# Gated cross-attention with eight experts on one core: idle products on TensorE, a regrouped head, moved routing, y in quarters

## What was changed

GpSimd computes the negated mean of each normalising (one more small operation) and adds it where the mean was subtracted. The first pair is normalised on VectorE and its third part is cut there too. The fills of the stack's padding move behind the first statistics. The loads of the fourth x and third mask are issued among the first. The steps of the routing of group 0 are placed later, each group gets its own semaphore, and the first transposed weights are taken in the last step, as the second expert tile changes places with other work. Of the last chunk's y, four quarters are scaled, turned (into four banks), added and stored one by one. TensorE executes 9 products that nothing reads at the start, 3 in the first projection and 9 before the first scores. Some work behind the attention is placed one tile later.

```diff
             def scale1(k):
                 pool.tensor_scalar(var1[:], mv1[:, k % 2, :, 1], EPS, None, ALU.add).then_inc(s_var1, 1)
-                pool.wait_ge(s_var1, k + 1)
+                pool.tensor_scalar(nmean1[:], mv1[:, k % 2, :, 0], -1.0, None, ALU.mult).then_inc(s_var1, 1)
+                pool.wait_ge(s_var1, 2 * k + 2)
                 pool.tensor_tensor(rstd1[:], var1[:], half[:], ALU.pow).then_inc(s_rstd1, 1)
...
+        def normalise1(eng, k):
...
+                eng.tensor_scalar(xn[:, i, :], xin[:, k % XIN_RING, i, 0:D], nmean1[:, i:i + 1], rstd1[:, i:i + 1],
+                                  ALU.add, ALU.mult).then_inc(s_xn, 1)
...
@@ sync
             load_x(2)
+            load_x(3)
+            load_mask(2)
...
-                if j < -1 and 3 <= j + 5 < PAIRS:
-                    load_x(j + 5)
...
-            store_result(CHUNKS - 1)
+            for t in range(CHUNK // P):
+                b = B - CHUNK // P + t
+                sp.wait_ge(s_result, CHUNKS + t)
+                sp.dma_start(out[b * P:(b + 1) * P, :], x1[:, b, :]).then_inc(s_out, 16)
@@ gpsimd
-                    normalise1(j + 4)
+                    if j + 4:
+                        normalise1(pool, j + 4)
...
-                if pair_exists(j + 3):
+                if pair_exists(j + 3) and j + 3:
                     cut_qk2(j + 3)
@@ scalar, last step
-                    copy_weights(0, qk_bank)
                     route_exp(1)
...
-                    copy_z3(1)
+                    copy_weights(0, qk_bank)
...
+                    act_e.activation(unused[:], half[:, 0:1], ACT.Silu)
                     copy_attn_t(6)
-                    act_e.activation(unused[:], half[:, 0:1], ACT.Silu)
+                    copy_z3(1)
...
-            copy_y(CHUNKS - 1)
+            for t in range(CHUNK // P):
+                act_e.activation(y_t[:, t * P:(t + 1) * P], y_bank[(CHUNKS - 1) % 2][:, t * P:(t + 1) * P], ACT.Copy,
+                                 scale=tanh_g[:, 1:2]).then_inc(s_y_sb, 1)
@@ vector
-                if j == FIRST_STEP:
-                    pad_k(0)
-                    pad_k(1)
...
                 if j == FIRST_STEP:
+                    normalise1(dve, 0)
+                if j == FIRST_STEP + 1:
+                    pad_k(0)
                     dve.wait_ge(s_first, N_FIRST)
...
                 if j == FIRST_STEP + 2:
+                    pad_k(1)
                     pad_k(2)
...
+                if j == LAST_STEP:
+                    route(1, 0, 1)
+                    route(0, 10, 16)
                 if pair_exists(j - 2):
                     residual(j - 2)
...
-                if j == 6:
-                    route(0, 8, 14)
...
                 if j == 6:
-                    route(0, 15, 22)
+                    route(0, 2, 9)
                 if j == LAST_STEP:
+                    route(0, 17, 22)
                     gate(0)
...
-                if j == 5:
-                    route(0, 2, 7)
...
-            finish(CHUNKS - 1)
+            for t in range(CHUNK // P):
+                dve.wait_ge(s_y_t, CHUNKS + t)
+                x1_t = x1[:, B - CHUNK // P + t, :]
+                dve.tensor_tensor(x1_t, last_bank[t][:, 0:D], x1_t, ALU.add).then_inc(s_result, 1)
@@ tensor
+            def keep_busy(n):
+                for k in range(n):
+                    pe.matmul(prob_banks[:, k % 2, :], busy[:, 0:P], busy[:], start=True, stop=True,
+                              skip_group_check=True)
+            pe.wait_ge(s_busy, 1)
+            keep_busy(9)
             pe.wait_ge(s_first, N_FIRST)
...
                 if k == 0:
+                    keep_busy(3)
                     turn_xn(0)
...
                 if j == -1:
                     pe.wait_ge(s_ident, 1)
+                    keep_busy(9)
...
                 if j == LAST_STEP:
-                    layer1(1)
+                    turn_weights(0, qk_bank)
...
+                if j == LAST_STEP:
+                    layer1(1)
...
-                if j == 6:
-                    turn_weights(0, qk_bank)
```

More of the change, by code:

```diff
@@ L79, in build @@
         y_bank = [value_bank, out_bank]
+        last_bank = [value_bank[:, :], z1_bank[0], z3_bank[0], z1_bank[1]]
         w_sb = sb("w_sb", [P, 4 * D])
@@ L94, in build @@
         half = sb("half", [P, 2])
+        busy = sb("busy", [P, CHUNK], BF16)
         unused = sb("unused", [P, 1])
@@ L108, in build @@
         rstd1 = sb("rstd1", [P, 2])
+        nmean1 = sb("nmean1", [P, 2])
         xn = sb("xn", [P, 2, D])
@@ L125, in build @@
         rstd2 = sb("rstd2", [P, 2])
+        nmean2 = sb("nmean2", [P, 2])
         xn2 = sb("xn2", [P, 2, D])
@@ L159, in build @@
         s_half = sem("s_half")
+        s_busy = sem("s_busy")
         s_pad_k = sem("s_pad_k")
@@ L222, in build @@
         s_logit_sb = sem("s_logit_sb")
-        s_route = sem("s_route")
+        s_route = sems("s_route", len(ROUTED))
         s_route_exp = sem("s_route_exp")
@@ L304, in products @@
             src = scratch[k % 2, 0:2 * apart_qk].rearrange("(w r) x -> r w x", w=2)[0:n * DK, :, heads]
[L305 to L310, removed]
+            row = 64 * g + {3: 0, 2: 1, 1: 1 + 4 * DK}[n]
+            rows_n = slice(row, row + 2 * n * DK - 1, 2)
             return stack[rows_n, k % STACK_RING, :, half].rearrange("r w h t -> r w (h t)"), src
@@ L320, in fill_first @@
                     eng.dma_start(dst, src).then_inc(done, 16)
+        def normalise1(eng, k):
+            eng.wait_ge(s_rstd1, k + 1)
+            need(eng, s_xn_t, k)
+            for i in range(2):
+                eng.tensor_scalar(xn[:, i, :], xin[:, k % XIN_RING, i, 0:D], nmean1[:, i:i + 1], rstd1[:, i:i + 1],
+                                  ALU.add, ALU.mult).then_inc(s_xn, 1)
         block = ctx.enter_context(nc.Block())
@@ L399, in _ @@
                     swap_mask(j + 3)
-                if j < -1 and 3 <= j + 5 < PAIRS:
-                    load_x(j + 5)
-                if 2 <= j + 5 < PAIRS:
+                if 3 <= j + 5 < PAIRS:
                     load_mask(j + 5)
@@ L438, in _ @@
                         store_result(c - 1)
-            store_result(CHUNKS - 1)
-            sp.wait_ge(s_out, 16 * CHUNKS)
+            for t in range(CHUNK // P):
+                b = B - CHUNK // P + t
+                sp.wait_ge(s_result, CHUNKS + t)
+                sp.dma_start(out[b * P:(b + 1) * P, :], x1[:, b, :]).then_inc(s_out, 16)
+            sp.wait_ge(s_out, 16 * (CHUNKS - 1 + CHUNK // P))
         @block.gpsimd
@@ L464, in cut_qk2 @@
             def cut_qk2(k):
[L465 to L473, removed]
+                pool.wait_ge(s_part1, k + 2)
+                pool.tensor_tensor(qk_parts[:, k % 2, 2:4], qk_rest[:], qk_parts[:, k % 2, 1:5:3], ALU.subtract)\
+                    .then_inc(s_parts, 1)
             def scale2(k):
@@ L478, in scale2 @@
                 pool.tensor_scalar(var2[:], mv2[:, k % 2, :, 1], EPS, None, ALU.add).then_inc(s_var2, 1)
-                pool.wait_ge(s_var2, k + 1)
+                pool.tensor_scalar(nmean2[:], mv2[:, k % 2, :, 0], -1.0, None, ALU.mult).then_inc(s_var2, 1)
+                pool.wait_ge(s_var2, 2 * k + 2)
                 pool.tensor_tensor(rstd2[:], var2[:], half[:], ALU.pow).then_inc(s_rstd2, 1)
@@ L485, in normalise2 @@
                 for i in range(2):
-                    pool.tensor_scalar(xn2[:, i, :], x1[:, 2 * k + i, :], mv2[:, k % 2, i, 0:1], rstd2[:, i:i + 1],
-                                       ALU.subtract, ALU.mult).then_inc(s_xn2, 1)
+                    pool.tensor_scalar(xn2[:, i, :], x1[:, 2 * k + i, :], nmean2[:, i:i + 1], rstd2[:, i:i + 1],
+                                       ALU.add, ALU.mult).then_inc(s_xn2, 1)
             def cut_x(k):
@@ L565, in behind_attention @@
                         normalise2(k)
-                for k, at in (5, 6), (6, 10), (7, 14):
+                for k, at in (5, 6), (6, 11), (7, 15):
                     if n == at:
@@ L582, in copy_xn_t, with cut_qk0 @@
                 act_e.activation(xn_t[:], in_bank[:, 0:2 * P], ACT.Copy).then_inc(s_xn_t_sb, 1)
-            def cut_qk0(k):
+            def cut_qk0(k, ws=(1, 0)):
                 need(act_e, s_scratch[k % 2], stored(k - 2) if k >= 2 else 0)
-                for w in (1, 0):
+                for w in ws:
                     act_e.wait_ge(s_qk, 2 * k + 2 - w if k == 0 else 2 * k + 2)
@@ L645, in route_exp @@
                 n = ROUTED[group]
-                act_e.wait_ge(s_route, ROUTE_STEPS * group + 2)
+                act_e.wait_ge(s_route[group], 2)
                 act_e.activation(r_a[:, n], r_a[:, n], ACT.Exp).then_inc(s_route_exp, 1)
@@ L686, in _ @@
                 if j == FIRST_STEP + 1:
+                    cut_qk0(0, (1,))
                     copy_xn_t(0)
-                    cut_qk0(0)
+                    cut_qk0(0, (0,))
                 elif pair_exists(j + 3):
@@ L750, in behind_attention @@
                     copy_attn_t(7)
-                if n == 9:
```

(45 more changed lines are left out.)

## The computation

```python
# x, ctx: (16, 128, 128), 16 heads of 8, mask (16, 1, 128, 128); both gates are scalars
x = x + tanh(g_xattn) * xattn(layernorm(x), ctx, ctx, mask)
x = x + tanh(g_ffn) * ffn(layernorm(x))

def xattn(q, k, v, mask):
    q, k, v = heads(q @ w_q.T + b_q), heads(k @ w_k.T + b_k), heads(v @ w_v.T + b_v)
    s = where(mask == 0, -1e9, q @ k.T / sqrt(8))
    return merge(softmax(s) @ v) @ w_out.T + b_out

def ffn(x):                                  # E = 8, K = 2, hidden 176
    scores = softmax(x @ gate_w.T)
    idx = top_k(scores + gate_b, 2)          # weights: scores at idx, 0 elsewhere
    h = silu((x @ w1 + b1) * (x @ w3 + b3))  # all experts, all tokens
    return sum_e weight_e * (h_e @ w2_e + b2_e) + shared_expert(x)
```

## The kernel as it stood

| what | before |
|---|---|
| median of 3 runs | 261.49 us |
| the profiled execution's own time, its span | 257.1 us, 255.3 us |
| PE busy | 218.4 us, 86% |
| DVE busy | 199.6 us, 78% |
| ACT busy | 166.8 us, 65% |
| POOL busy | 171.8 us, 67% |
| mean granted clock | 0.978 |
| chain of waits by engine | PE 39%, POOL 25%, DVE 14%, issue 12%, DMA 4% |
| PE busy in 0 to 14 us, 21 to 26 us, 45 to 86 us | 4.72, 3.44, 38.79 us |

### Profiler output for the unedited kernel

The page is one execution under the profiler, slowest core; times in us unless marked ns, Lnnn a source line. Parts: engine busy times, 40 slices in busy tenths (PEclk is TensorE's granted clock), DMA queues, the critical chain, the costliest instruction groups (busy, mean ns, idle before and its releaser), DMA issues.

```text
span 255.3 us, 5814 instructions
## 1 busy us (share of the span) xinstructions
PE 218.4 (86%) x2024; PEld 153.5 (60%) x2024; DVE 199.6 (78%) x388; ACT 166.8 (65%) x317; POOL 171.8 (67%) x193
## 2 busy tenths in 40 slices
PE   0554789999999989699987999899899999999962
PEld 0232445665676656366765778676688876888631
DVE  6364857898897979973599968799988899889861
ACT  2220137776677757369786879886898877887841
POOL 5983856779999676458459797544577755775730
PEclk9999999999999999989999999999999999999985
DMA  7169666767655463202524332132372543164101
GB/s 218 55 165 267 171 194 180 228 188 215 187 149 148 140 188 84 55 2 64 111 72 113 91 108 79 44 88 94 116 153 70 140 155 103 46 145 142 43 1 42
DMA packets 28663, 30.98 MB, mean 121 GB/s; under 512 B 4345, under 2 KB 20985, under 8 KB 28633
## 3 DMA queue, kind: packets, MB, share of 16 engines
q1 hardware_dynamic: 26848, 29.60, 41.9%
q10 hardware_dynamic: 760, 0.79, 1.2%
q0 software_dynamic: 1024, 0.21, 0.5%
HBM read 25.07 MB, written 4.26 MB: 115 GB/s over the span
## 4 chain that ended last, share of the span: by engine, by line
PE 39%; POOL 25%; DVE 14%; issue 12%; DMA 4%; SPq 2%; POOLq 1%; ACT 1%; DVEq 0%
POOL hid_lo L557 11%; DVE neg_max L825 4%; PE bank L1294 3%; POOL xn L455 3%; PE bank L1288 3%; DVE xin L1004 3%; PE bank L1289 3%; DMA stack<-max_t 2%; PE bank L1142 2%; PE score_banks L1082 2%; POOL stack L504 2%; PE score_banks L1106 2%; DMA xin<-xc 2%; PE score_banks L1228 2%; PE score_banks L1227 2%
## 5 line engine op out<-in xcount | busy, mean ns | idle before, releaser
L557 POOL TENSOR_TENSOR hid_lo<-xin,hid_hi 128x512 fp32r<-128x512 f32 x50 | 71.5, 1436 | 37.2 <-ACT hid_hi L741 34.6
L1004 DVE SCALAR_TENSOR_TENSOR xin<-act,ecols_sb,weight_rows 128x512 f32<-128x512 f32 x44 | 51.1, 1162 | 7.7 <-POOL hid_lo L557 6.5
L825 DVE TENSOR_REDUCE neg_max<-score_banks 128x8 f32<-128x1024 f32 x32 | 39.1, 1220 | 10.4 <-PE score_banks L1106 10.0
L741 ACT ACTIVATE hid_hi<-xin 128x512 fp32r<-128x512 f32 x52 | 32.6, 627 | 15.7 <-DVE xin L1004 14.1
L610 ACT ACTIVATE probs<-prob_banks 128x1024 f32<-128x1024 f32 x32 | 32.5, 1014 | 12.8 <-PE prob_banks L1119 12.8
L504 POOL DMA_DIRECT2D stack<-max_t x32 | 19.9, 623 | 19.5 <-ACT max_t L603 19.1
L736 ACT ACTIVATE act<-stack 128x512 f32<-128x512 f32 x48 | 30.1, 627 | 2.8 <-DVE stack L931 2.5
L1294 PE MATMUL bank<-hid_lo,we_hi 128*128 128x512 f32 x52 | 22.6, 435 | 4.5 <-POOL hid_lo L557 4.0
L1288 PE MATMUL bank<-hid_hi,we_hi 128*128 128x512 f32 x52 | 21.7, 417 | 0.8 <-ACT hid_hi L741 0.7
L1289 PE MATMUL bank<-hid_hi,we_lo 128*128 128x512 f32 x52 | 20.6, 395 | 0.0
L1082 PE MATMUL score_banks<-mask_add,ident_bf 64*64 64x512 bf16 x64 | 14.3, 440 | 6.5 <-DVE neg_max L825 5.1
(11 more groups left out here) (151 smaller groups left out, 579.1 us busy)
## 6 DMA issues: line engine op xcount, KB each, us to landing
weight_rows<-routing_scratch SPq DMA_DIRECT2D x16, 256.0 KB, 3.3
parts_scratch<-qk_parts SPq DMA_DIRECT2D x7, 384.0 KB, 3.2
stack<-parts_scratch SPq DMA_DIRECT2D x14, 192.0 KB
we_in<-experts SPq DMA_DIRECT2D x7, 312.0 KB, 4.1
xin<-xc SPq DMA_DIRECT2D x8, 256.0 KB, 4.2
mask_in<-mk SPq DMA_DIRECT2D x8, 256.0 KB, 3.3
stack<-parts_scratch SPq DMA_DIRECT2D x14, 128.0 KB
weight_rows<-routing_scratch SPq DMA_DIRECT2D x8, 224.0 KB, 3.0
```

The lines of the kernel that those rows point to most:

```text
L557: pool.tensor_tensor(hid_lo[:, n % HID_RING], hid[:, n % HID_SLOTS], hid_hi[:, n % HID_RING], ALU.subtract).then_inc(s_hid_lo, 1)
L741: act_e.activation(hid_hi[:, n % HID_RING], hid[:, n % HID_SLOTS], ACT.Copy).then_inc(s_hid_hi, 1)
L825: dve.tensor_reduce(neg_max[:, b % 2, :, 0, G * h:G * h + G], score_banks[:, :, :].rearrange("p g (h k) -> p g h k", h=G), AX.X, ALU.max, ...
L1004: dve.scalar_tensor_tensor(hid[:, k], act_of(n), ecols_sb[:, 2, m:m + 1], rows_m, ALU.add, ALU.mult).then_inc(s_hid, 1)
```

## A guess before measuring

The prediction put GpSimd on attention's chain of waits and left the expert tiles (130 to 246 us) unchanged. Gains 0.5 + 1.2 + 1.5 + 0.8 = 4.0 us gave 257.5 us, range 252.5 to 261.5.

## Timing with the edit

The kernel now needs 3.1% more time.

| | before | changed |
|---|---|---|
| median of the runs | 260.60 us (257.5 to 262.4) | 266.29 us (265.2 to 268.4) |
| ratio, 95% interval | | 1.031 (1.018 to 1.044) |
| the profiled execution's own time, its span | 257.1 us, 255.3 us | 268.4 us, 266.6 us |
| DVE, POOL busy | 199.6, 171.8 us | 201.4, 161.6 us |
| mean granted clock | 0.978 | 0.905 |

The change made the kernel slower, where 257.5 us were forecast. Medians are taken over all executions, intervals over those within 1.5% of the fastest of their kernel. The executions that were profiled lie at opposite ends: before's (257.1 us) is shorter than the four behind its median, the changed kernel's is its slowest. So their difference of 11.3 us in span is twice that of the medians (5.7 us), and has to be divided before it is explained.

The account below looks back on a forecast made before the run.

Parts of the forecast that it names:

- The routing, once on the chain, is spread. I let these cancel.: Attention: spreading the routing was set off against two more GpSimd operations of 0.23 us per pair; net nothing.
- The strongest way to slower: GpSimd bounds attention, sixteen extra operations stretch it about 4 us, later routing weights delay first experts: 265 us; slower, 0.12.
- The gains together, 4.0 us: Whole kernel: head 0.5 and 1.2, clock 1.5 and end 0.8 us, attention counted as nothing.
- Clock, 1.5 us: First scores: nine idle products may raise TensorE's clock, gaps may lose it; 1.5 of some 4 us counted.
- Head, 0.5 and 1.2 us: Up to first scores: first normalising on VectorE less two fills, 0.5 us; fourth x loaded earlier, 1.2 us.
- End, 0.8 us: Last microseconds: copy, transposes and addition overlap in quarters, but four stores issue one behind another; 0.8 us saved.

## Looking back

### Why the prediction was wrong

Forecast were 257.5 us, 1.5% faster; measured were 266.3 us against 260.6, 3.1% slower (1.8 to 4.4). The main cause is the new order of work in the last attention step: routing of the first tokens, the turning of their weights, and the second expert tile. With that order alone put back, the changed kernel took 258.1 us, a ratio of 0.995 (0.989 to 1.002) to the kernel before. From the last row maximum to the first weighting of an expert tile (the stretch, each read from one execution) it took 16.1 us before, 23.3 us changed and 16.7 us with the order put back.

**The step that failed: "The routing, once on the chain, is spread. I let these cancel."** The forecast put the moved routing at nothing, set off against GpSimd's extra operations, and had no term for the second expert tile, which changed places too. It looked only at what the routing steps leave (a 1.97 us one held up a row maximum before) and not at what they come to stand in front of. In the last step they stand ahead of the residual, and their result ahead of TensorE's work there.
- One step of 128x32 elements lasted 4.22 us beside three GpSimd cuts in a row. With steps 10 to 16 moved one step earlier, the longest in the last step was 1.00 us and the stretch 21.1 us; with the second tile in its old place as well, 19.4 us. The stall matters by its place: with the old order put back, a routing step lasted 2.56 us in the step before, and the loss was gone.
- The last six steps and the turned weights cost another 2.7 us of stretch by their place (19.4 against 16.7 us).
- The second tile behind the last scores: moved alone in the kernel before, the stretch was 19.5 us and the time 1.1% longer (0.6 to 1.6); its copy comes behind ScalarE's table load, and VectorE's gate of it, ahead of a division, waits 5.06 us. Putting back the tile alone in the changed kernel brought that gate nearer to the last row maximum (14.7 us for 18.6), but in the profiled execution TensorE then ran 12 us at a granted clock of 0.50 and the stretch stayed at 23.5 us. Four executions of that kernel took 259.6 to 267.5 us, so what the tile's place is worth there stays open.
- A part is TensorE's clock: having waited for the routing, it runs the next products at the lower level (1.92 us for 29 products where 32 took 1.08). How much of the 7.2 us is clock and how much is waiting, no run separates.

**The strongest way to slower** that the forecast named was GpSimd stretched by about 4 us and routing weights that come later, 265 us together, and slower by over 1% had a chance of 0.12. Later weights were in it, but by another way: the weights were to reach the first experts late. The first of them is sent to its rows 9.7 us ahead of the first weighting (10.1 before), and that weighting shows no wait. The routing steps hold up TensorE and VectorE before, in the attention step. That these 265 us lie near the measured 266.3 is luck: some 4 us of them were GpSimd's. GpSimd was not stretched by its sixteen extra operations: the extra operation takes 0.24 us, but two normalisings by addition take 0.88 us where by subtraction they took 1.59. GpSimd is busy 161.6 us for 171.8. That brought little or no time.

**The gains together, 4.0 us: at most 2.8.** With the order put back, all the rest of the change is worth a ratio of 0.995, and 0.989 at best.

**Clock, 1.5 us: nothing.** The forecast had the nine idle products before the first scores raise TensorE's clock. The idle products do raise the clock, and it is lost in the waits behind them. Added alone to the kernel before they gave 1.002 (0.997 to 1.008), and the lasting rise came near 39 us there with and without them. Without them the changed kernel took 264.5 us, a ratio of 1.022 (1.011 to 1.033) for 1.031, so they are not the cause of the loss. The Trainium skill, "TensorE: Matmul & The Clock Gate", Part 1, states that the default state is the throttled one and that activity releases it; the trace agrees (the first mask products took 0.64 us before and take 0.40 behind the idle products, and are at 0.64 again at 24.4 us, after a wait).

**Head, 0.5 and 1.2 us.** The forecast counted 0.5 us for the first normalising on VectorE, less the fills that now stand behind it, and 1.2 us for the fourth x loaded earlier. The statistics of the fourth x no longer wait, and the second row maximum starts 0.6 us earlier (25.59 for 26.18). The first starts 0.6 us later: its scores run 1.9 us earlier (19.96 for 21.85 us), but six fills stand in front of it on VectorE, two more than before, which were once done while it waited for input. The forecast had counted only the two fills ahead of the cuts. By the fifth both kernels are within 0.3 us (33.9 and 34.2), and the other kernels that were run reach it at 33.2 to 34.2 us with either head. So no gain is left that these profiles can show.

**End, 0.8 us for the last y in quarters: 0.6 measured**, from the last product's start to the end of the span.

**What is not the change.** 3.3 us of the profiles' difference lie ahead of the 25th row maximum. The changed kernel and four variants that run the same instructions up to there start it at 92.9, 92.2, 89.4, 89.6 and 90.6 us, the kernel before and two variants of it at 89.6, 91.6 and 92.8. So that piece is scatter between executions, and would have been explained in vain.

Left open: why the new order alone, put into the kernel before, costs only 1.5% (0.5 to 2.6) where the whole change costs 3.1% (1.8 to 4.4). The intervals overlap, so the difference may be none; if there is one, the order costs more together with the rest of the change, and no run shows with which part. Its stretch is 6.4 us longer than before's and its median only 3 to 4 us, but it was profiled in its slowest execution (264.2 us, the others 260.6 to 262.1) and the kernel before in a fast one. The step before the last is shorter there (the 32nd row maximum comes 21.1 us behind the 25th, before 22.7), but the changed kernel, with the same order, took 24.0, so the order is not shown to give anything back.

### What to carry to other kernels

A small operation that is moved has to be priced by what it comes to stand in front of on its own engine and on the engines that wait for its result, not by its 0.2 us. In a hand-over between two stages look at each in-order queue there: routing that is ready one step early costs little; in the last step it held TensorE, and through it the clock. And before a difference of two profiles is explained, cut it at common landmarks and see what variants with the same instructions scatter.

### What the runs showed of the hardware

- A VectorE TENSOR_TENSOR on SBUF that takes 0.19 us lasted 4.22, 4.23 and 4.24 us in three kernels (2.56, 2.18, 1.97 and 1.00 in others). Each ended within 0.15 us of the end of a GpSimd TENSOR_TENSOR: those of 4.2 us behind the third in a row, that of 2.56 us behind the second, the others behind the first or the one that ran. The Trainium skill, "SBUF — State Buffer", "Who interferes with whom", states that a VectorE instruction with two SBUF inputs contends with a GpSimd instruction that reads SBUF. The trace agrees, but the long waits went over several such instructions, and VectorE's record begins 0.50 us ahead of the first (120.54 and 121.04 us), while GpSimd still issued a DMA (119.81 to 121.03 us).
- GpSimd's TENSOR_SCALAR on 128x128 elements with two per-partition operands took 0.44 us with add and mult, 0.80 us with subtract and mult (0.88 and 1.59 us for two). The first operand also came from another tile; that was not tried apart.
- Nine products of 512 columns at the start left TensorE at the higher level (the projection at 6.3 us took 0.70 us), and by 10.9 us, after waits of 1.43 and 1.76 us, a pair of turns took 0.69 us where it had taken 0.44: products in front of a waiting stretch did not keep the clock.
- The profile's granted clock can be wrong at its start: before's shows 1.00 up to 39 us, where the same mask product takes 0.63 us as under a shown 0.50 elsewhere.
